# GpSimd's scatters of the first two chunks issued in pairs, each pair behind a wait on the attention's or the shared expert's progress

### What is the reference?

```python
x = x + layernorm(attn(layernorm(x)))     # q, k normed per head, rotary, causal softmax, out projection
x = x + layernorm(ffn(layernorm(x)))

def ffn(xf):                              # 2048 tokens of 256
    weights, indices = top_k(softmax(xf @ gate_w.T), 2)        # 2 of 8 experts
    weights = weights / weights.sum(-1, keepdims=True)
    combine = einsum('tk,tke->te', weights, one_hot(indices, 8))
    h = silu(einsum('td,edh->teh', xf, w_gate)) * einsum('td,edh->teh', xf, w_up)   # 176 wide
    out = einsum('teh,ehd,te->td', h, w_down, combine)
    sh = silu(xf @ shw_gate) * (xf @ shw_up) @ shw_down        # 352 wide
    return out + sigmoid(xf @ shgate_w)[:, None] * sh
```

### What does the change do?

GpSimd's list behind the attention loop gets waits. The scatters of tile 0 stay as they were. From tile 1 on, each pair (both choices of one tile) stands behind a wait: tiles 1 to 9 for `s_PT` at 119, 121, 122, 123, ... 128, so that the last pair of the first chunk follows `probs_lo` of the last head, 127; tiles 10, 11 and 12 for `s_uact` at 2, 3 and 4. `out_root(7)`, the root of the last batch's first norm, moves ahead of tile 12's scatters, and `ln2_root(7)` ahead of tile 13's. No instruction of another engine changes.

```diff
             scatter(0, 0, 0)
             scatter(0, 0, 1)
+            e.wait_ge(s_PT, NHEAD - 9)
             scatter(0, 1, 0)
             scatter(0, 1, 1)
             ln2_root(6)
             row_tokens(14, 16).then_inc(s_zrow, 1)
+            e.wait_ge(s_PT, NHEAD - 7)
             scatter(0, 2, 0)
             scatter(0, 2, 1)
             sw_lo(2)
+            e.wait_ge(s_PT, NHEAD - 6)
             scatter(0, 3, 0)
             scatter(0, 3, 1)
+            e.wait_ge(s_PT, NHEAD - 5)
             scatter(0, 4, 0)
             scatter(0, 4, 1)
...
+            e.wait_ge(s_PT, NHEAD)
             scatter(0, 9, 0)
             scatter(0, 9, 1)
+            e.wait_ge(s_uact, 2)
             scatter(1, 10, 0)
             scatter(1, 10, 1)
+            e.wait_ge(s_uact, 3)
             scatter(1, 11, 0)
             scatter(1, 11, 1)
+            out_root(7)
+            e.wait_ge(s_uact, 4)
             scatter(1, 12, 0)
             scatter(1, 12, 1)
-            out_root(7)
+            ln2_root(7)
             scatter(1, 13, 0)
             scatter(1, 13, 1)
-            ln2_root(7)
             scatter(2, 14, 0)
```

More of the change, by code:

```diff
@@ L2210, in _ @@
             sw_lo(2)
+            e.wait_ge(s_PT, NHEAD - 6)
             scatter(0, 3, 0)
             scatter(0, 3, 1)
+            e.wait_ge(s_PT, NHEAD - 5)
             scatter(0, 4, 0)
             scatter(0, 4, 1)
+            e.wait_ge(s_PT, NHEAD - 4)
             scatter(0, 5, 0)
             scatter(0, 5, 1)
+            e.wait_ge(s_PT, NHEAD - 3)
             scatter(0, 6, 0)
             scatter(0, 6, 1)
+            e.wait_ge(s_PT, NHEAD - 2)
             scatter(0, 7, 0)
             scatter(0, 7, 1)
+            e.wait_ge(s_PT, NHEAD - 1)
             scatter(0, 8, 0)
             scatter(0, 8, 1)
+            e.wait_ge(s_PT, NHEAD)
             scatter(0, 9, 0)
             scatter(0, 9, 1)
+            e.wait_ge(s_uact, 2)
             scatter(1, 10, 0)
             scatter(1, 10, 1)
+            e.wait_ge(s_uact, 3)
             scatter(1, 11, 0)
             scatter(1, 11, 1)
+            out_root(7)
+            e.wait_ge(s_uact, 4)
             scatter(1, 12, 0)
             scatter(1, 12, 1)
-            out_root(7)
+            ln2_root(7)
             scatter(1, 13, 0)
             scatter(1, 13, 1)
-            ln2_root(7)
             scatter(2, 14, 0)
```

### What did one profiled run look like?

The page is one execution under the profiler, slowest core; times in us unless marked ns, Lnnn a source line. Parts: engine busy times, 40 slices in busy tenths (PEclk is TensorE's granted clock), DMA queues, the critical chain, the costliest instruction groups (busy, mean ns, idle before and its releaser), DMA issues.

```text
span 697.6 us, 15537 instructions
## 1 busy us (share of the span) xinstructions
PE 635.1 (91%) x4430; PEld 583.8 (84%) x4430; DVE 568.4 (81%) x1925; ACT 565.5 (81%) x2175; POOL 556.0 (80%) x590
## 2 busy tenths in 40 slices
PE   3669999999999999999999999998749999999993
PEld 2457899999999999999999988998639888999981
DVE  6899999898888988889888899999728864555566
ACT  5679999999999989999999999899637645666634
POOL 5799889999999999999999999998743423666654
PEclk9699999999999999999999999999969999999998
DMA  8001114997440000000000000000614124443163
GB/s 338 5 1 32 47 54 146 334 334 222 4 44 1 2 1 2 1 2 1 1 2 1 2 1 2 1 24 11 218 69 138 69 72 111 126 131 116 69 249 121
DMA packets 50978, 54.20 MB, mean 78 GB/s; under 512 B 19824, under 2 KB 42608, under 8 KB 50768
## 3 DMA queue, kind: packets, MB, share of 16 engines
q1 hardware_dynamic: 47488, 43.84, 21.9%
q0 software_dynamic: 3408, 9.38, 3.7%
HBM read 23.76 MB, written 29.51 MB: 76 GB/s over the span
## 4 chain that ended last, share of the span: by engine, by line
POOL 61%; PE 20%; ACT 7%; issue 5%; another core or an unknown queue 2%; DVE 2%; DMA 1%; SPq 0%; ACTq 0%; POOLq 0%; DVEq 0%
POOL ropes L2013 13%; POOL ropes L2023 13%; POOL ropes L2016 11%; POOL rs L2001 11%; POOL hrow L2037 3%; POOL osb L2044 2%; POOL rs L1999 2%; PE pQ L458 2%; PE pQ L460 2%; PE pQ L459 2%; POOL lr L2001 2%; PE pO L458 1%; PE pA L731 1%; ACT ropes L973 1%
## 5 line engine op out<-in xcount | busy, mean ns | idle before, releaser
L458 PE MATMUL pQ<-W 128*128 128x512 f32 (+2 forms) x334 | 119.2, 357 | 10.0 <-DVE W L1382 5.2
L988 ACT ACTIVATE P<-P,nmx 128x128 f32<-128x128 f32 (+1 forms) x256 | 120.3, 503 | 0.0
L459 PE MATMUL pQ<-W 128*128 128x512 f32 (+2 forms) x334 | 114.3, 342 | 0.0
L460 PE MATMUL pQ<-W 128*128 128x512 f32 (+2 forms) x334 | 113.9, 341 | 0.0
L996 ACT ACTIVATE P<-P,rinv 128x128 f32<-128x128 f32 (+1 forms) x256 | 107.2, 492 | 1.8 <-DVE rinv L1455 1.6
L2013 POOL TENSOR_TENSOR ropes<-ropes 128x640 f32<-128x640 f32 x63 | 99.3, 1576 | 6.7 <-DVE ropes L1428 6.7
L1459 DVE TENSOR_TENSOR W<-pP,W 128x384 fp32r<-128x384 f32 x128 | 70.3, 549 | 40.9 <-ACT W L1001 37.0
L2023 POOL TENSOR_TENSOR ropes<-ropes 128x640 f32<-128x640 f32 x63 | 99.7, 1582 | 4.9
L458 PE MATMUL pO<-W 128*128 128x256 f32 (+1 forms) x323 | 95.1, 294 | 8.2 <-DVE W L1464 4.0
L973 ACT ACTIVATE ropes<-pQ 128x128 f32<-128x128 f32 x320 | 89.9, 312 | 14.5 <-POOL ropes L2023 12.2
L459 PE MATMUL pO<-W 128*128 128x256 f32 (+1 forms) x323 | 91.7, 284 | 0.0
(11 more groups left out here) (268 smaller groups left out, 2201.3 us busy)
## 6 DMA issues: line engine op xcount, KB each, us to landing
xs<-stage SPq DMA_DIRECT2D x1, 17550.0 KB, 58.4
stage<-xs SPq DMA_DIRECT2D x39, 130.0 KB
ropes<-in_ew SPq DMA_DIRECT2D x8, 608.0 KB
stage<-in_wqkv SPq DMA_DIRECT2D x3, 768.0 KB, 8.9
stage<-ys SPq DMA_DIRECT2D x4, 512.0 KB, 6.4
ropes<-ys SPq DMA_DIRECT2D x4, 512.0 KB, 7.5
out<-X SPq DMA_DIRECT2D x7, 256.0 KB, 2.0
X<-in_wo SPq DMA_DIRECT2D x1, 1536.0 KB, 13.4
```

The source lines that it names most:

```text
L458: e.matmul(out, lh, rh, start=start, stop=False, skip_group_check=True)
L459: e.matmul(out, lh, rl, start=False, stop=False, skip_group_check=True)
L460: return e.matmul(out, ll, rh, start=False, stop=stop, skip_group_check=True)
L988: a = e.activation(P[:, z, span(t)], P[:, z, span(t)], ACT.Exp, bias=nmx[:, z, t:t + 1], scale=-1.0, accum_out=sums[:, z, t:t + 1])
```

### How fast was the old version?

| | |
|---|---|
| time, median of 3 (range) | 697.92 us (695.83 to 700.13) |
| the profiled execution: its time, its span | 699.53 us, 697.6 us |
| TensorE matmul busy | 635.1 us (91%) |
| VectorE busy | 568.4 us (81%) |
| ScalarE busy | 565.5 us (81%) |
| GpSimd busy | 556.0 us (80%) |
| mean granted TensorE clock | 0.974 of full speed |
| chain that ended last | GpSimd 61%, TensorE 20%, ScalarE 7% |

### What was expected?

Where the change acts, the prediction saw the bound in waits on an unnamed queue, not an engine's work. About 10 us of waits and 1 to 2 us of clock were to go: 697.9 less 11, 687 us, range 681 to 697.

### Did it help?

The kernel now needs 1.6% less time.

| | before | after |
|---|---|---|
| time, median of 10 (range) | 697.79 us (695.68 to 700.13) | 686.92 us (684.51 to 688.65) |
| ratio, 95% interval | | 0.9843 [0.9823, 0.9863] |
| span of the profiled execution | 697.6 us | 684.7 us |
| first scatter to the second chunk's slots | 45.5 us | 32.8 us |
| first scatter to the third chunk's slots | 73.6 us | 61.7 us |

The kernel is 10.9 us faster. The profiled executions differ by 12.9 us; 1.0 us of that arose before the first scatter (486.53 against 485.56 us), the rest behind it. The three lower rows of the table are differences of starts in the timelines: 12.7 us are won by the time that VectorE writes the second chunk's slots, and 11.9 us are left at the end.

What follows compares the result with a forecast made beforehand.

Steps and rivals of the forecast that it cites:

- 13.9 us of the chain: Between 501.26 and 518.06 us: three waits of 1.26, 3.64 and 8.98 us on an unnamed queue; about 10 us expected to go.
- the clock: TensorE's granted clock, 0.55 over 520 to 525 us, would not fall so far: an estimated 1 to 2 us more gained.
- ScalarE's supply of instructions: Predicted cause of the stall at the last heads: ScalarE's instructions held up behind the scatters' transfers, until some 2.3 us after the last.
- The rule behind the step: Twelve scatters from 500.82 us on, held two behind each last head's probabilities, cannot build a backlog; about 10 us should go.
- the first piece of 1.26 us: First of the three waits on the unnamed queue from 501.26 us on; predicted probably to stay.
- each pair to hold ScalarE for about a microsecond: At the last heads, each held pair of scatters may still hold ScalarE for a microsecond, so about 10 of 12.6 us go.
- The other side: Rival at the last heads: any scatter in flight stalls ScalarE, 3 us a pair, 30 against 14 saved, some 707 us; slower: 0.10.
- The second fear: Part of the rival: the last scatters, now bound to the heads, delay the sorted tokens; no size of its own given.

### Why was the prediction right, and where its reading was wrong?

**The main cause.** The gain is a stall that went away. In the kernel before, GpSimd issued fourteen scatters in a row at one every 1.27 us beside the attention's last heads, and the semaphore signals by which TensorE tells the other engines that work is done came up to 10.4 us after its modelled end; ScalarE waited 1.3, 3.7 and 9.0 us for three of them and started 0.02 to 0.03 us behind each. With the scatters in short runs the latest signal of the heads is 2.8 us late, and the last heads take 12.7 us less. Five other arrangements that part these scatters or move them away (waits for the heads alone, pauses of GpSimd's own work, the run put behind the last head, and the last two with a root moved ahead) took 12.3 to 16.3 us off the same stretch; the one that left the run in place with a quarter of its bytes took nothing off it.

**The place and the size were right.** The prediction put 13.9 us of the chain down to a wait in this stretch, expected about 10 us of it to go and 1 to 2 us more from the clock, and came to 687 us; measured were 686.92 us. In the trace the pieces went from 13.9 to 3.1 us, so 10.8 us went. The heads' stretch lost 12.7 us, and the 1.9 us between the two is of the size that was put down to the clock: TensorE was granted 0.50 and 0.55 of full speed, the lower level of 1.2 GHz for all or most of the time, in the two stretches of 515 to 525 us before, after it had run 1.15 us in the 5 us from 510 us on and 0.78 us in the next 5 us; after the change it had 0.70 over 515 to 520 us and full speed behind that. The first of these two stretches before:

```profile
515.00:520.00 5.00, 0.78 (x2) 0.69 (x3) 1.33 (x7) 1.92 (x7) 0.72 (x1) 0.50 0.15 53
```

With all scatters from tile 4 on put behind the last head no piece was left in the heads, the granted clock was full from 500 to 525 us, and the heads' stretch lost 16.1 us, 2.2 us more than the 13.9 us of the pieces. That these 1.9 and 2.2 us are the clock's was not tried by itself.

**The cause was read wrongly.** The prediction took the stall for ScalarE's supply of instructions, held up behind the scatters' transfers, and said that the trace showed the coincidence alone. Both halves fall. TensorE's signals themselves were recorded late, and ScalarE started within 0.03 us of them, so it had its instruction and waited rightly. And from 502 us to the stall's end the DMA engines carried nothing but the scatters, as the DMA view of 502 to 518.5 us shows (queue, kind: packets, MB, share of 16 engines):

```profile
DMA packets 576, 1.60 MB, mean 97 GB/s; under 512 B 192, under 2 KB 192, under 8 KB 576
...
q0 software_dynamic: 576, 1.60, 27.1%
```

No packet of instructions came that could have ended the wait; the nearest on the two queues that carry them, q8 and q14, started at 501.55 and 524.51 us. The Trainium skill, "Runtime: NRT & Kernel Launch", section "Instruction fetch mechanics", says that each sequencer fetches its next page of instructions over a DMA queue of its own; by that a stall of ScalarE's supply would have ended with such a packet, and the trace has none. Nor was it the transfers: with rows of 64 in place of 260 floats the DMA engines were busy 8% in place of 28% over 510 to 515 us, and the stretch took 45.6 us, as it had (45.5 us). The rule behind the step, that less backlog means less delay, was still good, because spacing the issue and spacing the transfers are the same edit. That the forecast came so close is to that extent luck: it would have been the same number for a cause that the runs rule out.

**What stayed is not what was to stay.** The prediction left the first piece of 1.26 us in place and expected each pair to hold ScalarE for about a microsecond. The three pieces that are left, 1.39, 0.73 and 0.93 us, all stand where four scatters follow one another at 1.27 us (502.59 to 506.40 us) and two more soon after. ScalarE is not held by each pair: with 1.7 us of other work of GpSimd behind each pair no recorded signal of the heads was late by over 0.4 us.

**The other side did not come.** It was feared that any scatter in flight stops ScalarE anew, 3 us for each pair, and that the held scatters delay the sorted tokens. No run shows a cost of single pairs. The second fear points at a real cost, in a place that was not named: GpSimd's list also holds the two roots of the last batch's norms. With all scatters from tile 4 on put behind the last head, the heads gained 16.1 us and the kernel none (699.38 us, 1.0002 [0.9990, 1.0013]): VectorE waited 12.9 us for the first root, and with that root moved ahead ScalarE waited 15.9 us for the second (699.59 us, 1.0028 [1.0013, 1.0044]). With pauses in place of waits the same two roots came late and 694.84 us was the time. No run put both roots ahead of such scatters, so that the roots took the gain back rests on these waits; where all scatters from tile 4 on stood behind the last head, late signals (up to 8.7 us) had a part in it too. In the change the pairs go out beside the heads, and both roots stand earlier among the second chunk's scatters; ScalarE waits 2.2 us for the second one, as before.

**What stays open.** Why TensorE's signals, and not ScalarE's or VectorE's, come late while GpSimd issues scatters was not found. TensorE's ends are modelled, so the traces do not tell whether the signal was held or the writing of its results. Nor is it known how long a run of scatters it takes: with the run put behind the last head and one root moved ahead, no recorded signal was late during its first twelve scatters, but these started up to 2.5 us apart, and nine of the thirteen signals raised over the later half of them have no record. What the waits for the shared tiles' products, those ahead of tiles 1 to 3 and the moved roots add is 3 us by the traces and within the intervals of the timed runs (0.9843 [0.9823, 0.9863] with them, 0.9861 [0.9830, 0.9892] without).

### What carries over to other kernels?

An idle engine whose wait ends with "remote" or "an unknown queue" is a reason to set the time that the semaphore was raised beside the end of the instruction that raises it; here that showed a producer that was done by the profile's account, a signal that was late, and an innocent consumer. Where a run of scatters from GpSimd stands beside a chain that goes from TensorE to ScalarE, it is worth trying to cut it into pairs, by a wait on the chain or by other work of GpSimd; here both freed the heads. But whatever is held in a list in program order also holds what stands behind it, so small results that others need go ahead of the scatters first: 12.7 us won at the heads were worth 10.9 us with the roots in time, and 16.1 us were worth nothing with them, and signals further on, late.

### What did the runs show of the hardware?

TensorE's signals came up to 10.4 us late in the kernel before, and 12.0 us with rows of 64 floats in place of 260, beside scatters issued every 1.27 us; those of ScalarE and VectorE were never late by more than 0.15 us. The delay did not follow the bytes; GpSimd's record of a scatter of 128 rows is 0.96 us long with either length of row.

The record of the first chunk's last scatter in the kernel before ended at 515.72 us, but over 516 to 517 us its queue still held the DMA engines busy for 36.6% of their time (48 packets). The Trainium skill, "Perfetto Trace Analysis", section "DMA Instruction — SWDGE (GPSIMD)", says that such a record ends when the descriptors are written and not when the data has moved; the trace agrees.
